# Ten heads instead of eight with their softmax denominators summed by ScalarE, and their rows of target scores requested before the scale's trip

## The edit

Heads 8 and 14 of the sixteen, counted from 0 in `DIRECT` (maps 10 and 16), join the direct ones. The request for a direct head's row of target scores is placed before the spreading of the scale, of which it was behind before, together with the row of the source scores of a later head. The second batch's `split_h` moves seven tiles later in VectorE's order, and three of the eight products of layer 0's tile (1, 3) move ahead of the first turn of layer 1 on TensorE.

```diff
-DIRECT = tuple(FIRST_HEAD + i for i in (3, 5, 6, 7, 9, 11, 13, 15))
+DIRECT = tuple(FIRST_HEAD + i for i in (3, 5, 6, 7, 8, 9, 11, 13, 14, 15))
...
             for m in range(FIRST_HEAD, LAST_HEAD + 1):
+                if m in DIRECT[:-2]:
+                    spread_den_row(DIRECT.index(m) + 2)
                 if m == LAST_HEAD - 1:
                     spread_map_row(LAST_HEAD + 1)
                 spread_scale(m)
...
                     store_row_exps(1)
                 if m + 3 <= LAST_HEAD:
                     spread_row(m + 3)
-                if m in DIRECT[:-2]:
-                    spread_den_row(DIRECT.index(m) + 2)
...
-                    if m == FIRST_HEAD + 5 and k == 5:
+                    if m == FIRST_HEAD + 6 and k == 4:
                         split_h(1)
...
             mean(1)
 
+            products(1, 3, range(3))
+
             pe.wait_ge(acc_read, 2)
             pe.wait_ge(wa_copied, 2)
             turn(1, 0)
-            products(1, 3)
+            products(1, 3, range(3, T))
```

## What the kernel has to compute

```python
h = relu(layernorm(x))
hW = einsum('bnd,hde->hbne', h, W)
s1 = einsum('hbnd,hd->hbn', hW, a1); s2 = einsum('hbnd,hd->hbn', hW, a2)
e = softmax(leaky_relu(s1[..., :, None] + s2[..., None, :], 0.2), axis=-1)
att = where(adj > 0, e, -9e15)
x = x + einsum('hbnd,h->bnd', sigmoid(einsum('hbnm,hbmd->hbnd', att, hW)), avg_w) + avg_b
```

## Where the time went without the edit

| | |
|---|---|
| median of three runs | 421.11 us (421.05 to 421.61) |
| the profiled execution's own time | 421.72 us |
| its span on the slowest core | 419.9 us |
| busy, TensorE / VectorE / ScalarE | 408.9 / 370.9 / 318.0 us |
| line 1825 (sign sums of eight heads) in the chain that ended last | 2% of the span |
| TensorE's wait at line 1804 for ScalarE's off copy | 1.2 us |
| TensorE's longest wait at line 1841 for VectorE's work_t, at 160.3 us | 1.1 us |
| TensorE's wait before layer 1's first turn of batch 0, at 44.9 us | 0.45 us |

### One profiled run, no edit

The page is one execution under the profiler, slowest core; times in us unless marked ns, Lnnn a source line. Parts: engine busy times, 40 slices in busy tenths (PEclk is TensorE's granted clock), DMA queues, the critical chain, the costliest instruction groups (busy, mean ns, idle before and its releaser), DMA issues.

```text
span 419.9 us, 6687 instructions; the slowest of 8 cores (417.8 to 419.9 us)
## 1 busy us (share of the span) xinstructions
PE 408.9 (97%) x2434; PEld 264.2 (63%) x2434; DVE 370.9 (88%) x631; ACT 318.0 (76%) x506; POOL 67.4 (16%) x79
## 2 busy tenths in 40 slices
PE   7999999999999998989999999999999999999997
PEld 7899874445545544444554545555455579999896
DVE  4899999899989999795997999888899987879794
ACT  4667578689999999579999999998989414536330
POOL 2060750200000320000000020000410001616150
DMA  6930046042141631418154060460411210000011
GB/s 195 314 134 2 2 102 106 5 96 62 39 103 41 112 73 28 101 67 139 25 129 97 5 151 8 94 150 2 102 52 50 65 37 2 2 1 2 2 52 50
DMA packets 10752, 29.35 MB, mean 70 GB/s; under 512 B 2528, under 2 KB 3552, under 8 KB 10720
## 3 DMA queue, kind: packets, MB, share of 16 engines
q1 hardware_dynamic: 10576, 28.92, 28.3%
q10 hardware_dynamic: 144, 0.01, 0.0%
HBM read 27.67 MB, written 1.25 MB: 69 GB/s over the span
## 4 chain that ended last, share of the span: by engine, by line
PE 63%; DVE 15%; DMA 6%; issue 4%; ACT 2%; SPq 1%; DVEq 0%; ACTq 0%
PE ps L1712 36%; PE ps L1720 13%; DVE tiles L835 6%; PE ps L1841 5%; DMA scale_row<-scales_d 3%; PE ps L1804 3%; PE ps L1825 2%; PE ps L1606 2%; DMA v_raw<-row_exps_d 2%; DVE work_t L953 1%; DMA row_exps_d<-head_rows 1%; DVE stats L642 1%; DMA scales_d<-scale_t 1%; DVE x_all L861 1%; PE ps L1582 1%
## 5 line engine op out<-in xcount | busy, mean ns | idle before, releaser
L1712 PE MATMUL ps<-tiles,v 128*128 128x512 f32 x512 | 227.3, 595 | 0.0
L835 DVE SCALAR_TENSOR_TENSOR tiles<-r_row,batch_cols,mask_gt 128x1024 f32<-128x1024 f32 x127 | 158.4, 1279 | 10.3 <-PE ps L1712 10.0
L1712 PEld LDWEIGHTS ps<-tiles,v 128*128 128x128 f32 x512 | 94.4, 190 | 108.0 <-issue 104.7
L1720 PE MATMUL ps<-v,tiles 128*128 128x129 f32 x768 | 92.8, 277 | 1.5 <-DVE tiles L835 0.9
L1720 PEld LDWEIGHTS ps<-v,tiles 128*128 128x128 f32 x768 | 88.7, 192 | 3.7 <-issue 3.1
L1392 ACT ACTIVATE sign<-r_row,batch_cols 128x1024 bf16<-128x1024 f32 x64 | 67.9, 1135 | 0.7 <-POOL weight_part L575 0.7
L536 POOL TENSOR_TENSOR rstd<-var_eps,minus_half 128x8 f32<-128x8 f32 x8 | 17.2, 2145 | 192.0 <-DVE var_eps L653 117.3
L835 DVE SCALAR_TENSOR_TENSOR tiles<-r_row,q,mask_gt 128x1024 f32<-128x1024 f32 x29 | 37.1, 1300 | 0.5
L1841 PEld LDWEIGHTS ps<-w_heads,work_t 128*128 128x128 f32 x256 | 30.7, 192 | 10.9 <-issue 9.9
L1411 ACT ACTIVATE leaky<-leaky,den_bias 128x1024 f32<-128x1024 f32 x32 | 36.3, 1136 | 0.0
L1411 ACT ACTIVATE work<-work,den_bias 128x1024 f32<-128x1024 f32 x32 | 36.3, 1135 | 0.0
(11 more groups left out here) (188 smaller groups left out, 406.5 us busy)
## 6 DMA issues: line engine op xcount, KB each, us to landing
scale_row<-scales_d SPq DMA_DIRECT2D x16, 512.0 KB, 5.6
r_row<-row_exps_d SPq DMA_DIRECT2D x15, 512.0 KB, 7.7
tiles<-adj_t_in SPq DMA_DIRECT2D x7, 512.0 KB, 12.6
h_t<-row_exps_d SPq DMA_DIRECT2D x5, 512.0 KB, 8.9
v_raw<-row_exps_d SPq DMA_DIRECT2D x2, 512.0 KB, 9.0
scales_d<-scale_t SPq DMA_DIRECT2D x64, 1.0 KB
out<-x_all SPq DMA_DIRECT2D x3, 256.0 KB, 2.1
off<-w_out_in SPq DMA_DIRECT2D x1, 640.0 KB, 12.1
```

The costliest lines, as they stand in the source:

```text
L835: nc.vector.scalar_tensor_tensor(tiles[:, k, :], r_row[:, m % ROWS, :], q_j, mask[:, k, :], ALU.max, ALU.mult).then_inc(tile_ready, 1)
L1712: last = nc.tensor.matmul(acc_t(m, half), v[:, m % 2, k, 0:D], tiles[:, k, half * HALF:(half + 1) * HALF], start=(k == 0), stop=(k == T - 1))
L1720: last = nc.tensor.matmul(acc(m, it, 0, V1), tiles[:, k, it * P:(it + 1) * P], v[:, m % 2, k, 0:V1], start=new_bank, stop=(k == T - 1), sk ...
```

## A guess before measuring

The prediction took ScalarE's in-order stream to bound the kernel through the last head's denominators: 14.1 - 7.7 - 4.4 gave about +2.0 us, less 0.4 gained on TensorE, about +1.5, so 422.5 us, between 420.0 and 424.3.

## Timing with the edit

Run time went up by 1.1%.

| | before | after |
|---|---|---|
| median of six runs each | 421.53 us | 426.06 us |
| ratio after / before, 95% interval | | 1.0108, 1.0087 to 1.0129 |
| profiled execution, span of the slowest core | 419.9 us | 425.8 us |
| mean of the eight cores' spans in it | 419.0 us | 423.5 us |

The kernel became slower by 4.5 us, three times the +1.5 us that were forecast, and lies outside the range of 420.0 to 424.3. Executions in which cores of one die or both ran at a lower granted clock (two of the kernel before, 472.3 and 474.1 us, and one of the kernel with its requests put back, 490.0 us) are left out of all times and ratios here.

The account below looks back on a forecast made before the run.

Parts of the forecast that it names:

- no slack: End of the heads: last denominators ended at 330.30 before and VectorE took them at 330.42, so their delay reaches the end.
- How much later they come: ScalarE's last denominators: 14.1 - 7.7 - 4.4 leaves them about 2.0 us later.
- 14.1 us of added work: ScalarE's stream: a head by signs holds it 11.5 us, a direct one 18.6; two converted are 14.1 us more.
- a vanished wait for a row of target scores: ScalarE's stream: the earlier request takes away its wait of 7.7 us.
- waits for projections that could be filled: ScalarE: they sum to 10.0 us, but the longest, 5.6, follows the last denominators, so at most 4.4 can be filled.
- The rest turns into waiting for the last denominators: TensorE: of its gains only that at layer 1's first turn moves everything; the others become waiting.
- The gain ahead of the stream: TensorE at layer 1's first turn, ahead of ScalarE's unbroken run: up to 0.45 us, moving everything by perhaps 0.4.
- TensorE's own savings: TensorE: sign sums of about 1.05 us for each of two heads, waits of 1.2 and 1.1, up to 0.45 at layer 1.
- the case that ScalarE did not bind: Behind the last denominators: VectorE and the scale's trip catch up, TensorE's 4.9 us count, and the kernel ends near 416.5.

## Looking back

### Why the prediction had the direction but a third of the size

The main cause of the outcome is that ScalarE got more work than it had free time for, in a stream whose end the kernel waits for. Two heads turned from signs to direct sums add 13.5 us of busy time (318.0 to 331.5). With one of the two left by signs the kernel took 419.5 us, against 426.06 with both and about 421.5 before: by the ratios to the kernel before, the second conversion alone costs about 5.9 us, because it takes the stream past its free time. Of the 4.5 us by which the changed kernel is slower, 3.1 are the later end of ScalarE's last denominators, and 1.7 are the price of TensorE's clock, which fell while TensorE waited for them; other stretches give 0.3 back.

- **ScalarE binds, through the last head's denominators.** The forecast said that they had no slack. Right: before, VectorE took them 0.12 us after they were ready, and after, it stands waiting for them for 4.2 us. With the requests for the rows of target scores put back behind the trip of a head's scale through DRAM, a wait of 5.3 us in the mean came back into ScalarE's stream, the last denominators ended 5.5 us later, and the kernel took 431.8 us.
- **How much later they come: forecast 2.0, measured 3.1 us in the mean of the cores. This term was mis-sized.** The forecast took 14.1 us of added work, less 7.7 for a vanished wait for a row of target scores, less 4.4 for waits for projections that could be filled. The 7.7 were the slowest core's; the eight cores had 3.8 to 7.7, 5.4 in the mean. Their waits for projections were 5.0 in the mean instead of 4.4, which gave a part back. After the change no core has either wait, all eight take the same time from their first tanh to their last denominators within 0.1 us, and the seven that had waited less for the row lost more. The slowest core's own delay was 1.3 us, less than forecast. Part of that is that an idle piece on ScalarE's timeline reads about 0.1 us short, as two activations in a row overlap by as much: each is 1.14 us long, and eight in a row took 8.43 us, so they start 1.04 us apart. So that core's four vanished waits gave an estimated 0.4 us more, and those of the eight cores 0.5 in the mean. The measured delay and the vanished waits together then put the added work at an estimated 13.8 us on that core (1.3 + 12.1 + 0.4) and at 13.9 in the mean (3.10 + 5.36 + 4.96 + 0.46), so the 14.1 us of the forecast were nearly right.
- **"The rest turns into waiting for the last denominators." This step stopped too early: it put the price of the waiting at nothing, without a reason.** TensorE had finished its work ahead of the projection 4.1 us earlier than before on core 5, and then stood still for 5.42 us. The granted clock fell from 1.0 to 0.50, from 2.4 to 1.2 GHz, and the projection behind the wait took 3.75 us instead of 2.02. The stretch from the last denominators to the last head's work grew from 10.22 to 11.89 us, by 1.7 us, and lies on the path. With 76 small matmuls in the hole, and all else as in the changed kernel, the clock stayed at 1.00, the projection took 2.02 us, the stretch 10.14 us and the kernel 423.9 us. The Trainium skill, TensorE: Matmul & The Clock Gate, section "What's actually happening", says that the engine's clock is gated by how busy it has been lately and that the throttled state is the default. The trace agrees: the clock stood at 0.50 before the projection began, and the work of the 76 matmuls kept it at 1.00.
- **The gain ahead of the stream: forecast 0.4, measured 0.55 us** between TensorE's mean for layer 0's second batch and ScalarE's first tanh. Right but for 0.15 us. It was there in the same size with both heads by signs and the other edits kept, so it is not the heads that gave it.
- **TensorE's own savings, 4.9 us for the case that ScalarE did not bind.** This case was not forecast to happen, and the changed kernel does not show it. With one head converted ScalarE has room again, 3.8 us of those savings are left, and only 1.4 us came out (1.8 in the mean of the eight cores). In part this is the same reading of one core: of the savings, 1.2 us are a wait for ScalarE's off copy, which stood on core 5 and with 0.7 us on one more; the other six had none. The rest of the shortfall stays open. (4.9 us off 421.1 is 416.2, not the 416.5 that the forecast named.)

Added up, in the mean of the cores: +0.25 at the start, -0.55, +3.10, +1.67 and 0.0 give the 4.5 us. Instead of +2.0 - 0.4 it was +3.1 - 0.55 + 1.7, and 0.25 at the start, most of it one core that was some 2 us late there. With both heads by signs and the other edits kept, the kernel took 421.58 us (ratio 1.0010, 0.9998 to 1.0022), so the earlier requests, the later split of h and the moved products together did not change the time of the slowest core in that kernel, though the mean of the eight cores fell by 0.9 us. In the changed kernel the earlier requests alone are worth about 6.1 us, by the ratios with and without them.

For the length of ScalarE's work: the Trainium skill, ScalarE: Activation LUTs, section "What ACT_TABLE_LOAD costs", prices an activation with a bias from a column at about 280 ns + 0.833 ns per element, which is an estimate of 1.133 us for 1024 elements, and lets two in a row overlap by about 93 ns. The trace agrees: 1.14 us each, 1.04 us apart.

Left open: whether the earlier requests lengthen the scale's trip on single cores when both heads go by signs, which of the two heads is the better one to convert, and what it would give if VectorE prepared the projection's input ahead of its wait for the last denominators.

### What to carry to other kernels

Before moving work to an engine, add up its free time ahead of the last result that others wait for, on every core and not only on the slowest one: a wait on a DMA differs from core to core (3.8 to 7.7 us here), and removing it helps the slowest most and the others less. What went past that free time came out at the end one for one here (5.3 us of wait put in, 5.5 us later). Then look at what the engines that were relieved will do while they wait: here TensorE, idle for 5.4 us in front of work on the critical path, lost its clock for that work as well (1.7 us), and 76 small matmuls that nothing reads held it.

### What the runs showed of the hardware

- After an idle stretch of 5.42 us TensorE's granted clock was 0.50, and sixteen records of matmuls of 128x128 in fp32 took 3.75 us instead of 2.02 (3.4 to 3.8 on the eight cores). With 76 small matmuls in that stretch and 1.18 us of idle time behind them it stayed at 1.00.
- 76 matmuls of 128x128 bf16 took 4.41 us, 58 ns each, at the full clock.
- The same request, for a row of 4 KB spread over 128 partitions, kept ScalarE waiting between 3.8 and 7.7 us on the eight cores of one execution.
